# Adjacency transposed by DMA from SBUF to SBUF in both layers of a two-layer graph attention

## The diff under test

The transposes of TensorE, the masks of GpSimd, and their way through DRAM are gone. SyncE issues DMA transposes of the fp16 words from `stage` to a new tile `turned` in SBUF: four per chunk of 1024 neighbours, each 128 partitions by 512 words. VectorE in layer 1 and ScalarE's seeds in layer 2 read that tile's bytes with a step of two. Layer 2 loads the adjacency again with the casting DMAs; a chunk of `stage` is loaded again as soon as it has been turned, and turned again when its units have been used.

```diff
@@ -116,7 +114,7 @@
         STAGE = sb("stage", [P, 2, SUBS * CHUNK], i32)
         WORK = sb("work", [P, 6, 2 * ROWS], fp32)
         RN = sb("ratio_more", [P, 2, 2 * ROWS], fp32)
-        MK = sb("edges_out", [P, QC, UC * 2 * ROWS], u8)
+        TB = sb("turned", [P, QC, UC, ROWS], fp16)
         OS = sb("out_t", [P, ROWS], fp32)
         ON = sb("out_rows", [P, SUBS, P + 2], fp32)
         H = sb("h", [P, SUBS, P], fp32)
...
@@ -169,11 +167,9 @@
         X = pb("x_banks", [P, 4, ROWS], fp32)
 
 
+        TURN_IN = SUBS * 16
         ADJ = STAGE[:, 1, :].bitcast(u8).rearrange("p (q c j) -> p q c j", q=QC, c=SUBS)
         WORDS = ADJ.bitcast(fp16)
-        AT = T[:, :, :, :].bitcast(fp16).rearrange("p a b n -> p (a b) n")[:, :, 0:ROWS]
-        ML = STAGE[:, 0, :].bitcast(u8).rearrange("p (q n) -> p q n", q=QC)
-        EDGES = nc.dram_tensor("edges_t", (NB * QC, P, UC * 2 * ROWS), u8, kind="Internal").ap()
         R = [WORK[:, 0, :], WORK[:, 1, :], RN[:, 0, :], RN[:, 1, :]]
         WM = WORK[:, 2:6, :]
 
...
@@ -479,10 +472,29 @@
 
         dve_chain = sem("dve_chain")
 
-        def load_edges(sp, b, q):
-
-            sp.dma_start(ML[:, q, :], EDGES[bass.ds(b * QC + q, 1), :, :].rearrange("a p n -> p (a n)"))\
-                .then_inc(mask_in[q], 16)
+        def turned(q, v):
+
+            return TB[:, q, v, :].bitcast(u8).rearrange("p (i h) -> p h i", h=2)
+
+        def turn(sp, turns, q):
+
+            sp.wait_ge(adj_in[q], 32 * (turns + 1))
+            sp.sem_inc(sp_seen, 1)
+            for c in range(SUBS):
+                sp.dma_start_transpose(TB[:, q, :, c * P:(c + 1) * P], WORDS[:, q, c, :]).then_inc(tb_in[q], 16)
+
+        def load(pool, b, k, q):
+
+            for c in range(0, SUBS, 2):
+                src = adj[bass.ds(b * ROWS + c * P, 2 * P), k * CHUNK:(k + 1) * CHUNK]
+                pool.dma_start(ADJ[:, q, c:c + 2, :], src.rearrange("(p w) j -> p w j", w=2))\
+                    .then_inc(adj_in[q], 16)
+
+        def load_next(pool, turns, b, k, q):
+
+            pool.wait_ge(tb_in[q], TURN_IN * turns)
+            pool.sem_inc(pool_seen, 1)
+            load(pool, b, k, q)
 
         h_chain = sem("h_chain")
 
...
@@ -530,16 +543,15 @@
                                         skip_group_check=True)
             return last
 
-        def seed(slot, q, i):
-
-            return nc.scalar.activation(T[:, slot, :, :].rearrange("p h i -> p (h i)"),
-                                        ML[:, q, i:i + 2 * ROWS], ACT.Copy, scale=MASK_STEP, bias=-EDGE * MASK_STEP)
+        def seed(slot, q, v):
+
+            return nc.scalar.activation(T[:, slot, :, :], turned(q, v), ACT.Copy, scale=MASK_DROP, bias=-MASK_DROP)
 
         def first_seed(act, slot):
 
             act.wait_ge(primed, slot + 1)
-            act.wait_ge(mask_in[0], 16)
-            seed(slot, 0, slot * 2 * ROWS).then_inc(seeded, 1)
+            act.wait_ge(tb_in[0], TURN_IN * (NB + 1))
+            seed(slot, 0, slot).then_inc(seeded, 1)
 
         def opening_sp(sp):
             flag = []
...
@@ -554,23 +566,17 @@
                         sp.dma_start(A2[:, :], a.rearrange("(k p) o -> p (k o)", p=P)).then_inc(a_in, 16)
                         sp.dma_start(G[:, 0, :].rearrange("p (s w) -> p s w", w=2), cv.rearrange("(s p w) -> p s w", p=P, w=2)).then_inc(cv_in, 16)
 
-            def keep_edges(b, q):
-
-                sp.wait_ge(mask_ready, (b * QC + q + 1) * UC)
-                sp.sem_inc(sp_seen, 1)
-                sp.dma_start(EDGES[bass.ds(b * QC + q, 1), :, :].rearrange("a p n -> p (a n)"), MK[:, q, :])\
-                    .then_inc(mask_out[q], 16)
-
+            for q in range(QC):
+                turn(sp, 0, q)
             sp.wait_ge(shifts_ready, 1)
             flag.append(sp.value_load(FLAG[0:1, 0:1], min_val=0, max_val=1))
-            with sp.Fori(0, NB - 1) as b:
+            with sp.Fori(1, NB) as b:
                 for q in range(QC):
-                    keep_edges(b, q)
+                    sp.wait_ge(w_ready, (b - 1) * UN + (q + 1) * UC)
+                    turn(sp, b, q)
             for q in range(QC):
-                sp.wait_ge(mask_out[q], 16)
-                load_edges(sp, 0, q)
-            for q in range(QC):
-                keep_edges(NB - 1, q)
+                sp.wait_ge(w_ready, (NB - 1) * UN + (q + 1) * UC)
+                turn(sp, NB, q)
             return flag[0]
 
         def opening_pool(pool):
...
@@ -590,31 +596,27 @@
 
             pool.memset(WH[:, :, P + 2:P + 3], 1.0).then_inc(consts, 1)
 
-            def load(b, q):
-
-                for c in range(0, SUBS, 2):
-                    src = adj[bass.ds(b * ROWS + c * P, 2 * P), q * CHUNK:(q + 1) * CHUNK]
-                    pool.dma_start(ADJ[:, q, c:c + 2, :], src.rearrange("(p w) j -> p w j", w=2))\
-                        .then_inc(adj_in[q], 16)
-
-            def edges(b, behind, last=False):
-
-                for u in range(UN):
-                    q = u // UC
-                    if u % UC == 0 and behind > 0:
-                        pool.wait_ge(mask_out[q], 16 * b)
-                    pool.wait_ge(w_ready, b * UN + u + 1)
-                    pool.wait_ge(mask_go, b * UN + u + 1)
-                    pool.sem_inc(mask_seen, 1)
-                    i = u % UC * 2 * ROWS
-                    pool.tensor_scalar(MK[:, q, i:i + 2 * ROWS], WM[:, u % 4, :].bitcast(i32), MASK_DOWN, 1.0,
-                                       ALU.mult, ALU.mult).then_inc(mask_ready, 1)
-                    if u % UC == UC - 1 and not last:
-                        load(b + 1, q)
-                    if u == at(5) and behind > 1:
-                        fin_pool_norms(pool, fin, b - 2)
-                    if u == at(10) and behind > 0:
-                        fin_pool_rstd(pool, fin, b - 1)
+            def edges(b, behind):
+
+                if behind > 1:
+                    fin_pool_norms(pool, fin, b - 2)
+                load_next(pool, b + 2, b + 2, 0, 0)
+                if behind > 0:
+                    fin_pool_rstd(pool, fin, b - 1)
+                for q in range(1, QC):
+                    load_next(pool, b + 2, b + 2, q, q)
+
+            def last_edges(b, half):
+
+                def more(q):
+                    to, u = CHUNKS[QC * half + q]
+                    load_next(pool, b + 2, to, u // UC, q)
+
+                fin_pool_norms(pool, fin, b - 2)
+                more(0)
+                fin_pool_rstd(pool, fin, b - 1)
+                for q in range(1, QC):
+                    more(q)
 
             pool.wait_ge(consts, 1)
             pool.tensor_copy(J[:, 0:P - 1], ident[:, 0:P - 1])
...
@@ -622,14 +624,17 @@
             pool.tensor_copy(J[:, P:P + 1], ident[:, P - 1:P]).then_inc(matrix_ready, 1)
             pool.wait_ge(x_in[3], 16)
             for q in range(QC):
-                load(0, q)
+                load(pool, 0, q, q)
+            for q in range(QC):
+                load_next(pool, 1, 1, q, q)
             pool.wait_ge(shifts_ready, 1)
             flag.append(pool.value_load(FLAG[0:1, 0:1], min_val=0, max_val=1))
             edges(0, 0)
             edges(1, 1)
-            with pool.Fori(2, NB - 1) as b:
+            with pool.Fori(2, NB - 2) as b:
                 edges(b, 2)
-            edges(NB - 1, 2, True)
+            last_edges(NB - 2, 0)
+            last_edges(NB - 1, 1)
             return flag[0]
 
         def opening_act(act):
...
@@ -793,15 +798,13 @@
 
                 g = b * UN + u
                 dve.wait_ge(ratio_ready, g + 1)
-                dve.wait_ge(t_ready, g + 1)
+                if u % UC == 0:
+                    dve.wait_ge(tb_in[u // UC], TURN_IN * (b + 1))
                 if not (first and u < 4):
                     dve.wait_ge(pv_done, g - 3)
-                    dve.wait_ge(mask_ready, g - 3)
-                if not (first and u == 0):
-                    dve.sem_inc(mask_go, 1)
+                dve.sem_inc(unit_seen, 1)
                 nc.vector.scalar_tensor_tensor(
-                    out=halves(WM[:, u % 4, :]), in0=halves(R[u % 4]), scalar=1.0,
-                    in1=AT[:, u % 4, :].bitcast(u8).rearrange("p (i h) -> p h i", h=2),
+                    out=halves(WM[:, u % 4, :]), in0=halves(R[u % 4]), scalar=1.0, in1=turned(u // UC, u % UC),
                     op0=ALU.max, op1=ALU.mult).then_inc(w_ready, 1)
                 for part, start, n in parts:
                     steps(part, n if u >= start else 0)
...
@@ -906,18 +908,6 @@
             pe.wait_ge(shifts_ready, 1)
             flag.append(pe.value_load(FLAG[0:1, 0:1], min_val=0, max_val=1))
 
-            def transposes(b, u, first):
-                g = b * UN + u
-                q = u // UC
-                if u % UC == 0:
-                    pe.wait_ge(adj_in[q], 32 * (b + 1))
-                if not (first and u < 4):
-                    pe.wait_ge(w_ready, g - 3)
-                j = u % UC * P
-                for c in range(SUBS):
```

(96 more changed lines are left out.)

## What the kernel has to compute

```python
# layer 1
Wh = h @ W
e = leaky_relu((Wh @ a1)[:, None] + (Wh @ a2)[None, :], negative_slope=0.2) + 0.5 * cv_values[:, None]
att = softmax(where(adj > 0, e, -9e15), axis=1)
x = layernorm(x + elu(att @ Wh))
# layer 2: cosine scores of keys and queries
Qn, Kn = cos_normalize(x @ Wq.T), cos_normalize(x @ Wk.T)
att = softmax(where(adj > 0, Kn @ Qn.T, -9e15), axis=1)
prop = att @ x                      # a row without edges keeps its x
x = layernorm(x + 0.5 * prop + 0.5 * x)
```

## Where the time went without the edit

| | |
|---|---|
| median of 3 runs | 677.58 us (676.65 to 677.91) |
| the profiled execution | 677.67 us, span 676.0 us, granted clock 0.995 |
| TensorE busy | 651.2 us, 96% |
| VectorE / ScalarE / GpSimd busy | 536.2 / 520.3 / 220.6 us |
| casting loads, queue q0 | 16.78 MB, 17408 packets |
| masks and other transfers, queue q1 | 37.97 MB, 17.8% of 16 engines |
| chain that ended last | TensorE 85%, VectorE 5%, ScalarE 4%, issue 3% |

### One profiled run, no edit

One profiled execution on the slowest core, in us unless ns is written; L12 is line 12 of the kernel. 1 busy time (PEld: TensorE's weight loads), 2 busy tenths in 40 slices (PEclk: granted clock), 3 DMA queues, 4 the chain that ended last, 5 costly groups with the idle time before them and its releaser, 6 DMA issues.

```text
span 676.0 us, 13347 instructions
## 1 busy us (share of the span) xinstructions
PE 651.2 (96%) x4418; PEld 455.5 (67%) x4418; DVE 536.2 (79%) x960; ACT 520.3 (77%) x754; POOL 220.6 (33%) x232
## 2 busy tenths in 40 slices
PE   6899999999999999999899999999999999999994
PEld 6599999999999999998344444444444444444442
DVE  4875979888888888796987858888787878868885
ACT  3694756777787676766989879888988889888893
POOL 3376677676767676644101000010010100001000
PEclk9999999999999999999999999999999999999998
DMA  6999787788969698761120200212111120221000
GB/s 146 105 131 132 114 124 111 93 124 117 131 101 131 85 143 100 123 187 65 33 64 1 93 32 32 79 64 78 33 55 62 54 78 31 66 69 35 16 0 31
DMA packets 33732, 55.18 MB, mean 82 GB/s; under 512 B 4641, under 2 KB 25505, under 8 KB 33697
## 3 DMA queue, kind: packets, MB, share of 16 engines
q0 software_dynamic: 17408, 16.78, 27.6%
q1 hardware_dynamic: 16288, 37.97, 17.8%
HBM read 86.20 MB, written 18.87 MB: 155 GB/s over the span
## 4 chain that ended last, share of the span: by engine, by line
PE 85%; DVE 5%; ACT 4%; issue 3%; DMA 1%; DVEq 0%; SPq 0%; ACTq 0%
PE x_banks L933 31%; PE t_banks L1441 7%; PE x_banks L1453 7%; PE t_banks L1443 7%; PE t_banks L1442 7%; PE x_banks L1452 7%; PE x_banks L1451 7%; PE t_banks L918 3%; PE x_banks L301 2%; DVE y L407 1%; DVE work L802 1%; PE t_banks L877 1%; ACT work L1216 1%; ACT ratio_more L1216 1%; PE x_banks L310 1%
## 5 line engine op out<-in xcount | busy, mean ns | idle before, releaser
L933 PE MATMUL x_banks<-wh,work 128*128 128x129 f32 x2048 | 255.3, 279 | 2.5 <-DVE work L802 2.2
L933 PEld LDWEIGHTS x_banks<-wh,work 128*128 128x128 f32 x2048 | 238.4, 192 | 5.9 <-DVE work L802 3.9
L610 POOL TENSOR_SCALAR edges_out<-work 128x1024 uint8<-128x1024 int32 x128 | 135.8, 1061 | 100.2 <-DVEq L801 74.3
L535 ACT ACTIVATE t_banks<-stage 128x1024 f32<-128x1024 uint8 x128 | 131.6, 1028 | 8.5 <-PE t_banks L528 3.9
L284 POOL TENSOR_TENSOR rstd<-rstd,minus_half 128x4 f32<-128x4 f32 x15 | 20.6, 1376 | 295.2 <-DVEq L1350 283.4
L1441 PE MATMUL t_banks<-qk_t 128*128 (+1 forms) x256 | 97.2, 380 | 3.5 <-ACT t_banks L535 2.7
L802 DVE SCALAR_TENSOR_TENSOR work<-ratio_more,t_banks 128x1024 f32<-128x1024 f32 x64 | 77.8, 1218 | 26.4 <-ACT ratio_more L664 14.5
L1442 PE MATMUL t_banks<-qk_t 128*128 (+1 forms) x256 | 97.2, 380 | 0.0
L1453 PE MATMUL x_banks<-work,v_parts 128*128 128x512 f16 x256 | 97.1, 379 | 0.0
L1451 PE MATMUL x_banks<-work,v_parts 128*128 128x512 f16 x256 | 97.1, 379 | 0.0
L1443 PE MATMUL t_banks<-qk_t 128*128 (+1 forms) x256 | 97.0, 379 | 0.0
(11 more groups left out here) (155 smaller groups left out, 633.2 us busy)
## 6 DMA issues: line engine op xcount, KB each, us to landing
stage<-in_adj_dram POOLq DMA_DIRECT2D x64, 256.0 KB, 8.0
edges_t<-edges_out SPq DMA_DIRECT2D x32, 512.0 KB, 3.3
stage<-edges_t SPq DMA_DIRECT2D x32, 512.0 KB, 3.4
x_rows<-in_x_dram SPq DMA_DIRECT2D x4, 512.0 KB, 5.4
out_dram<-y SPq DMA_DIRECT2D x7, 256.0 KB, 2.2
out_dram<-h_exp SPq DMA_DIRECT2D x2, 128.0 KB, 1.8
w_ext<-in_L_gnn_W_dram SPq DMA_DIRECT2D x1, 64.0 KB, 2.1
w_raw<-in_L_gnn_Wq_dram SPq DMA_DIRECT2D x1, 64.0 KB, 2.2
```

Source lines behind the costliest of these rows:

```text
L610: pool.tensor_scalar(MK[:, q, i:i + 2 * ROWS], WM[:, u % 4, :].bitcast(i32), MASK_DOWN, 1.0, ALU.mult, ALU.mult).then_inc(mask_ready, 1)
L933: last = nc.tensor.matmul(ACC[:, c, 0:P + 1], WM[:, u % 4, i:i + P], V0[:, jt, :], start=(jt == 0 and c % 2 == 0), stop=(jt == NT - 1), sk ...
```

## On the chip

Slower: a run takes 5.4% more time than it did.

| | us | ratio to before (95% interval) |
|---|---|---|
| before | 677.72 (676.65 to 677.91, 4 runs) | |
| after | 715.18 (711.25 to 722.4, 4 runs) | 1.0537 (1.046 to 1.0614) |

The change costs 37.5 us. Of the four runs of the changed kernel the one that was profiled, at 722.4 us (span 720.7), is a slow one, and the ratio is of the other three (711.25 to 718.63). The profile is read for where the time goes; its sizes are too large by up to 11 us in all, and the record doesn't show in which stage.

A forecast was written before the change was run, and what follows sets the result against it. The prediction took TensorE to bound both layers: 28 us of its transposes saved in layer 1, less 9 for VectorE's wait on GpSimd, gives 19, and 677.58 - 19 = 658 us, range 644 to 715 us.

The forecast's parts named there:

- TensorE sets the pace of layer 1: Layer 1: TensorE leads, busy 268.94 of 274 us; dropping its 0.22 us transposes from 128 units saves 28 us, 19 after a hole.
- Sixteen transposes may take 2.2 us each in a block of 36 us: Layer 1: sixteen DMA transposes must pass per block of about 36 us, 2.2 us each, beside the loads; their duration was unknown.
- They are issued most of a block ahead: DMA transposes: issued most of a block before use, so only their throughput counts, not their latency; no time was added.
- GpSimd's masks are off the path: Layer 1: removing GpSimd's 135.8 us of byte masks gains nothing directly, though VectorE waits for GpSimd's powers once a block.
- Layer 2 stays bound by TensorE: Layer 2: TensorE busy 259.29 of 260 us; 64 more casting loads should fit at DMA share 0.15, so no term.
- The way to the other side: Transposes on one queue: at 3 us each, both layers bound, near 780 us; at 2.5, layer 1 alone, near 690; slower 0.34.

## Review

### Why the prediction was wrong

The forecast was 658 us, the time 715.18. The main cause: in layer 1 the 16 DMA engines have casting loads and transposes to pass at the same time, the two crowd each other, and a block then takes longer than TensorE needs for it. One block of 512 rows needs 8 casting loads and 16 transposes. By the queues' shares of the profiled spans, a transpose took 0.99 us of the 16 engines and a load 3.1. The same sum for the kernels that had ordinary copies of the same bytes, or nothing, in place of the transposes ("light" loads bring an eighth of the bytes):

| DMAs per block | engines' time of a block | block of layer 1, measured |
|---|---|---|
| loads only | 8 x 2.94 = 23.5 us | 33.4 us |
| light loads, six copies a chunk | 4 + 24 x 0.52 = 16 us | 33.3 us |
| loads, four copies a chunk | 8 x 3.00 + 16 x 0.66 = 34.6 us | 35.1 us |
| loads, six copies a chunk | 8 x 2.98 + 24 x 0.61 = 38.4 us | 36.3 us |
| loads, four transposes a chunk (the change) | 8 x 3.13 + 16 x 0.99 = 40.8 us | 38.9 us |

(The block is the time from first to last product x 16/127 units. With loads alone it is 33.4 us, and light loads don't shorten it further, so there TensorE, VectorE and their hand-overs set it. Packets overlap, so a block can be shorter than its sum.)

The order of the blocks follows the engines' time. Without any turning the kernel took 671.09 us, with ordinary copies in place of the transposes 682.98, with six copies a chunk 695.76, and with these six copies beside light loads 669.02. So neither loads nor copies alone cost anything much; together they do, and 24.7 of the 44 us between no turning and the change came back with six copies a chunk.

The engines' times in the table are measured in the crowd, and for the transposes this matters. From 380 to 400 us of the changed kernel no load ran, and eight transposes took a DMA share of 0.26 of 20 us (last but one figure of the row):

```profile
380.00:400.00 20.00, 20.00 (x97) 10.06 (x95) 15.58 (x25) 16.98 (x19) 1.32 (x1) 1.00 0.26 53
```

That is 0.65 us each, against 0.99 in the whole run. Eight copies without loads took 0.24 of 20 us in the kernel with four copies a chunk, 0.60 us each, against 0.66 in that kernel's whole run. At the price without loads the change would come to 8 x 2.94 + 16 x 0.65 = 33.9 us a block, beside the 33.1 of four copies and about what TensorE's own block takes. So that the engines would be full could be added up; that a transpose would take half as much again beside the loads, and a copy a tenth more, only the runs showed, and why no run shows.

Point by point:

- *TensorE sets the pace of layer 1, and its transposes cost 0.22 us a unit, 28 us in all, of which 19 would be gained.* Right as a mechanism. Without turning, layer 1 became 22.8 us shorter, and VectorE, busy for 172.29 of the 200 us from 100 to 300 us, fitted into the shorter blocks about as assumed.
- *Sixteen transposes may take 2.2 us each in a block of 36 us, beside the loads.* This is the step that failed. It gave the transposes the whole block, as if their queue had engines of its own; the DMA share of 0.72 was read and not used. The profile before held the room: 8 loads of 2.9 us leave 36 - 23 = 13 us of the engines' time, 0.8 us for a transpose and not 2.2. The transposes took 0.99 beside the loads. The Trainium skill, "DMA: Bandwidth & Descriptors", section "Issuing engines are not separate DMA queues", states that DMAs of all issuing engines run on the same 16 DMA engines and interleave. The trace agrees. Where no load ran, eight transposes landed in 2.5 us, and the 148 from 20 to 380 us, nearly all beside loads, had a median of 6.9 and a maximum of 19.8. The transposes of the changed kernel from 380 to 400 us, without loads (duration of the issue, ns, and landing, us):

```profile
L484 SPq DMA_TRANSPOSE turned<-stage x8: 1189/1270/1272, 381.5 to 396.1; - x8
...
DMA to landing us min/median/max: 2.4/2.5/2.5
```

  and from 20 to 380 us:

```profile
L484 SPq DMA_TRANSPOSE turned<-stage x148: 1189/1356/5632, 21.1 to 372.9; - x148
...
DMA to landing us min/median/max: 2.5/6.9/19.8
```

- *They are issued most of a block ahead, so only throughput counts, not latency.* Wrong twice. At the start nothing is ahead: the first product came at 39.5 in place of 27.3 us. In the kernel without turning, whose first chunks are plain copies, it came at 39.7: the first chunk's copies were issued by 23.4 us, with 6 loads of the other chunks issued before them, and the last landed 16 us later. And GpSimd issues a chunk's next load only when the chunk is turned, in the same program as the powers that VectorE's norms wait for, so a late tile stops those too. VectorE's waits in the changed kernel from 30 to 380 us (us, times, longest):

```profile
DVE work L806 <- DMA turned<-stage: 24.9, 3, 13.1
DVE work L806 <- POOL rstd L277: 24.4, 2, 16.0
...
DVE norms L338 <- POOL norms L283: 7.5, 3, 4.3
```

  The second and third are such powers: 32 us beside 24.9 for the tile itself. (In the kernel before, VectorE waited 1.2 us for GpSimd's powers in layer 1.) With six copies a chunk, putting the powers ahead of the load took the time from 695.76 to 683.23 us.
- *GpSimd's masks are off the path.* They were. But in GpSimd's new program the powers stand behind waits for the turned chunk, which is what the 32 us show.
- *Layer 2 stays bound by TensorE, no term there.* Nearly right: its sums took 340.5 us in place of 336.2, and 336.1 to 336.4 with four copies a chunk, with none, with six, and with six and light loads (338.4 with six and GpSimd's powers first, in an execution of 691.03 us).
- *The way to the other side: a transpose of small packets takes 2.5 us of the one queue, and layer 1 ends near 690 us.* The right place and the wrong quantity. Without loads a transpose was issued in 1.27 us, and 16 of them fill 20 of 36 us. Between 60 and 340 us, beside the loads, an issue took 1.95 us on average, 31 of a block's 38.9 us, so the queue was slowed by the crowd and still not full. The sum was off too: 16 x 2.5 = 40 us in place of 36 makes 8 x 4 = 32 us more, near 710 and not 690. The range's upper end of 715 us lies beside the time, but no term of the prediction gives it; that is luck.

When TensorE stood idle it also paid in clock. The busy row of the changed kernel from 100 to 120 us:

```profile
100.00:120.00 20.00, 8.03 (x57) 7.83 (x56) 4.37 (x14) 4.00 (x6) 3.33 (x5) 0.67 1.21 103
```

TensorE was busy for 8.03 of 20 us, and the granted clock was 0.67 on average, so partly at its level of 2.4 GHz and partly at that of 1.2. After the hole that ended at 265.65 us, three units took 8.04 us where they took 5.37 before it (chain of waits, start us, us):

```profile
235.52 5.37 PE x_banks L923 x48
...
259.45 2.60 DMA turned<-stage
...
262.23 1.67 POOL norms L283
...
265.65 8.04 PE x_banks L923 x48
```

What stays open: the last 16 to 19 us, from six copies (695.76) to four transposes (715.18, or 711.73 without the profiled run). The engines' time of a block differs by 40.8 - 38.4 = 2.4 us, 19 over eight blocks, but that it explains the gap is not shown: from four to six copies the engines' time grew by 3.8 us a block and the block by 1.2 only, and the change's figures are of an execution of 722.4 us. SyncE also needs 1.27 us to issue a transpose where no load runs, and 0.65 for a copy. In sum that doesn't set them apart, since SyncE was issuing for 83% of the time from 60 to 340 us with transposes and for 86% from 60 to 320 us with six copies; but a longer single issue may make a chunk late, and no run tests it.

### What to carry to other kernels

Before moving work from an engine to DMA, add up the DMA engines' own time in the stage where it goes: here loads already took 23 of 36 us, and transposes that took 10 us without loads (16 x 0.65) took 16 beside them and did not fit, though their queue was empty before. An off-path engine that waits for a DMA in its program delays whatever stands behind that wait; put short work that others need in front of it. And ask what the first tile will cost, before anything is ahead of it: here 12 us.

### What the runs showed of the hardware

- A DMA transpose from SBUF to SBUF of 128 KB took 0.65 us of the 16 engines where no load ran, 202 GB/s by that time, and 0.99 us (132 GB/s) over a run in which most stood beside casting loads. Ordinary copies of the same 128 KB in pieces of 256 bytes took 0.52 us beside light loads, 0.60 where no load ran and 0.61 to 0.66 over runs with full loads. The Trainium skill, "DMA: Bandwidth & Descriptors", section "Latency and other measured facts", gives 261 GB/s for DMA transposes with a non-contiguous middle dimension, measured on one kernel, and some 350 to 400 for the contiguous case; the measurements here are lower, by a quarter without loads and by half beside them.
- The copies slowed loads little and loads slowed copies much: a load's median landing went from 7.3 us without turning to 8.1 beside six copies a chunk, while the copies' went from 2.3 us beside light loads to 4.9 beside full ones, up to 15.6.
